# Layer norm scale as a power on GpSimd, and the squared norms of four groups in one pass of 32-column matmuls

### Which function is being tuned?

```python
def _layernorm(x, axis=-1, eps=1e-5):
    m = jnp.mean(x, axis=axis, keepdims=True)
    v = jnp.var(x, axis=axis, keepdims=True)
    return (x - m) / jnp.sqrt(v + eps)

# x: (4, 4096, 1024) float32; 16 heads of 64
xn = _layernorm(x, axis=-1)
# attention: q and k get a positional table added, causal softmax, out @ Wo
q = split_heads(xn @ Wq) + pos;  k = split_heads(xn @ Wk) + pos;  v = split_heads(xn @ Wv)
scores = where(causal, (q @ k^T) * DIM_K ** (-0.5), -max)
s = merge_heads(softmax(scores) @ v) @ Wo
# ffn, weights int32 / 127
h = silu(xn @ wg^T) * (xn @ wu^T)
g = silu(h @ wd^T)
return x + s * g
```

### What does the change do?

The scale becomes (var + eps) to the power -0.5: VectorE adds eps, GpSimd raises to the power. ScalarE's Ln and Exp for it are gone. The identity is loaded first, on the queue of the input tiles; the other constants are loaded once input tile 3 has landed. GpSimd now forms the scales between its issues of weight loads.

The squares of four groups stay in four buffers, and four matmuls of 32 columns each write their sums to the four partition quarters of one PSUM buffer; one maximum over it serves four groups. Each partition quarter then holds another group's maximum, so a further small matmul (unit "b") spreads the 12 maxima of a pair over all partitions, from which the bound is formed. A pair has 3 norm units and one "b" unit where it had 12 norm units.

```diff
@@ def pair_pieces(p, v_units):
-        norm = [(owed, None)] if owed else []
-        owed = ("n" + u[0], p, u[2])
+        if owed:
+            out[-1].append((owed, None))
+        owed = ("n", p, i // 4) if i % 4 == 3 else None
         if v_units:
-            out.append([(v_units.pop(0), None)] + norm)
-        else:
-            out[-1] += norm
-    out += [[(u, None)] for u in v_units[:1]] or [[]]
-    out[-1].append((owed, None))
+            out.append([(v_units.pop(0), None)])
+            if owed:
+                out[-1].append((owed, None))
+                owed = None
+    if owed:
+        out.append([(owed, None)])
+    out.append([(u, None) for u in v_units[:1]] + [(("b", p, 0), None)])
     out += [[(u, None)] for u in v_units[1:]]
...
@@ sync
-                for n in range(4):
-                    sync.dma_start(out=x_tile(n)[:], in_=x_rows[n]).then_inc(x_landed[n], 16)
-                for n in range(4, NT):
+                sync.dma_start(out=ident[:], in_=d["ident"]).then_inc(ident_landed, 16)
+                for n in range(NT):
...
@@ gpsimd
-                for hc in range(HC):
+                def scale_of(g, tile=None):
+
+                    cols = slice(0, 4) if tile is None else slice(tile, tile + 1)
+                    gpsimd.wait_ge(var_done, g + 4 if tile is None else tile + 1)
+                    gpsimd.tensor_tensor(rstd[g % 2][:, cols], var[g % 2][:, cols], powers[:, cols], ALU.pow
+                                         ).then_inc(rstd_done, 1)
+
+                gpsimd.dma_start(out=wgu[0][:], in_=d["wgu"][0]).then_inc(wgu_landed[0], 16)
+                gpsimd.memset(powers[:], -0.5).then_inc(powers_set, 1)
+                gpsimd.wait_ge(powers_set, 1)
+                for n in range(4):
+                    scale_of(0, n)
+                for hc in range(1, HC):
                     if hc >= 4:
                         hidden_done(hc - 4)
-                    elif hc >= 1:
+                    else:
                         gpsimd.wait_ge(x_landed[4 * hc - 1], 16)
                     gpsimd.dma_start(out=wgu[hc % 4][:], in_=d["wgu"][hc]).then_inc(wgu_landed[hc % 4], 16)
-                    if hc == 20:
+                    if hc < 4:
+                        scale_of(hc)
+                    if hc in (8, 12, 16, 20):
+                        scale_of(hc // 4 + 2)
+                    if hc == 21:
...
@@ tensor, fill
-                    elif unit[0] in ("nk", "nq"):
-                        s = NSQ[unit]
-                        tensor.wait_ge(sq_done, s + 1)
-                        tensor.matmul(dst[:], ones[:], sq[s % 2][:], start=True, stop=True
+                    elif unit[0] == "n":
+                        _, p, i = unit
+                        tensor.wait_ge(consts_landed, 48)
+                        tensor.wait_ge(sq_done, 12 * p + 4 * i + 4)
+                        for g in range(4):
+                            mm = tensor.matmul(dst[32 * g:32 * g + 32, :], ones[:, 0:32], sq[g][:],
+                                               start=True, stop=True)
+                        mm.then_inc(fill_full, 1)
+                    elif unit[0] == "b":
+                        tensor.wait_ge(spread_done, unit[1] + 1)
+                        tensor.matmul(dst[:, 0:12], ones[:], spread[:], start=True, stop=True
                                       ).then_inc(fill_full, 1)
...
@@ scalar
-                def scale_of_tile(n):
...
-                def scale_of(g):
-                    scalar.wait_ge(stats_done, 4 * (g + 1))
-                    scalar.activation(lnv[g % 2][:], mv[g % 2][:].rearrange("p (i two) -> p i two", two=2)[:, :, 1],
-                                      AF.Ln, bias=eps[:, 0:1]).then_inc(rstd_ln, 1)
-                    scalar.wait_ge(rstd_ln, g + 4)
-                    scalar.activation(rstd[g % 2][:], lnv[g % 2][:], AF.Exp, scale=-0.5).then_inc(rstd_done, 1)
...
-                for n in range(4):
-                    scale_of_tile(n)
                 for n in range(4):
                     turned_out(n)
                 for u in range(len(GU)):
-                    if u in LN_OWN:
-                        scale_of(LN_OWN[u])
                     if u in (2, 6, 12):
...
@@ vector, stats
+                    elif i == 3:
+                        vector.wait_ge(stats_done, n + 1)
+                        vector.tensor_scalar(var[g][:], mv[g][:].rearrange("p (i two) -> p i two", two=2)[:, :, 1],
+                                             1e-5, None, ALU.add).then_inc(var_done, 1)
...
@@ vector, fill
-                    elif unit[0] in ("nk", "nq"):
-                        kind, p, g = unit
+                    elif unit[0] == "n":
+                        _, p, i = unit
                         vector.wait_ge(fill_full, n + 1)
...
+                        vector.reduce_max(norm[:, i:i + 1], src[:], axis=AX.X).then_inc(fill_read, 1)
+                        if i == 2:
+                            vector.wait_ge(fill_read, n + 1)
+                            for c in range(3):
+                                op = vector.tensor_scalar(spread[:, 4 * c:4 * c + 4], sel[:], norm[:, c:c + 1],
+                                                          None, ALU.mult)
+                            op.then_inc(spread_done, 1)
+                    elif unit[0] == "b":
+                        p = unit[1]
+                        vector.wait_ge(fill_full, n + 1)
+                        vector.reduce_max(kall[:], src[:, 0:8], axis=AX.X).then_inc(kall_done, 1)
...
```

More of the change, by code:

```diff
@@ L56, in host_inputs @@
         ident=np.eye(128, dtype=bf), ones=np.ones((128, 128), dtype=bf),
-        eps=np.full((128, 1), 1e-5, np.float32),
+        sel=(np.arange(128)[:, None] == 32 * np.arange(4)[None, :]).astype(np.float32),
         wqk=np.ascontiguousarray(np.stack([columns(Wk, 128), columns(Wq, 128)], axis=2)
@@ L153 @@
 MORE = [3, 5, 11, 20, 22, 30]
-LESS = [0, 7, 13, 17, 25, 27, 29, 31, 33]
+LESS = [0, 7, 13, 17, 25, 29, 31, 33]
 FIRST = pair_pieces(0, [("v", 0, c) for c in range(NT)])
@@ L173 @@
             UNIT[_u] = len(UNIT)
[L174 to L177, removed]
 def kq_ready(p):
@@ L200, in stats_after @@
     return [4 * g + u - a for g, a in LN_AT.items() if 0 <= u - a < 4]
-def rstd_after(u):
-    return [g for g, a in LN_AT.items() if u - a == 4]
 def norm_after(u):
@@ L220, in build_program @@
             ("pos", [128, S], F32), ("masks", [128, 256], BF16), ("ident", [128, 128], BF16),
-            ("ones", [128, 128], BF16), ("eps", [128, 1], F32), ("wqk", [NP, 128, 2 * E], F32),
+            ("ones", [128, 128], BF16), ("sel", [128, 4], F32), ("wqk", [NP, 128, 2 * E], F32),
             ("wv", [NP // 2, 128, 2 * E], F32), ("wo", [E, E], F32),
@@ L262, in build_program @@
     rs = at("rs", XR + 12288, [512], F32)
-    sq = [at(f"sq{i}", XR + 14336 + 1024 * i, [512]) for i in range(2)]
+    sq = [at(f"sq{i}", a, [512]) for i, a in enumerate(
+        (XR + 14336, XR + 15360, SMALL + 1376, SMALL + 2400))]
     wqk = at("wqk_s", NB_, [2 * E])
@@ L274, in build_program @@
     bias = at("bias", SMALL + 1024, [NP * NJ], F32)
-    eps = at("eps_s", SMALL + 1152, [1], F32)
-    kmax = at("kmax", SMALL + 1184, [8], F32)
+    powers = at("powers", SMALL + 1152, [4], F32)
+    norm = at("norm", SMALL + 1184, [4], F32)
     kall = at("kall", SMALL + 1216, [1], F32)
-    qmax = at("qmax", SMALL + 1248, [NP * NJ], F32)
+    spread = at("spread", SMALL + 1248, [12])
+    sel = at("sel_s", SMALL + 1280, [4], F32)
     st = [at(f"st{i}", SMALL + 1376 + 64 * i, [12], F32) for i in range(8)]
     mv = [at(f"mv{i}", SMALL + 1888 + 32 * i, [8], F32) for i in range(2)]
-    lnv = [at(f"lnv{i}", SMALL + 1952 + 32 * i, [4], F32) for i in range(2)]
+    var = [at(f"var{i}", SMALL + 1952 + 32 * i, [4], F32) for i in range(2)]
     rstd = [at(f"rstd{i}", SMALL + 2016 + 32 * i, [4], F32) for i in range(2)]
@@ L310, in build_program @@
         turned = [pf[i][:].bitcast(BF16) for i in range(2)]
-        consts_landed, masks_landed = sem("consts_landed"), sem("masks_landed")
+        ident_landed, consts_landed = sem("ident_landed"), sem("consts_landed")
+        powers_set = sem("powers_set")
         x_landed, xr_landed = sems("x_landed", OT), sems("xr_landed", 4)
-        bn_done, stats_done, rstd_ln, rstd_done = (sem("bn_done"), sem("stats_done"),
-                                                   sem("rstd_ln"), sem("rstd_done"))
+        bn_done, stats_done, var_done, rstd_done = (sem("bn_done"), sem("stats_done"),
+                                                    sem("var_done"), sem("rstd_done"))
         xn_done, turn_done, turn_read = sem("xn_done"), sem("turn_done"), sem("turn_read")
@@ L324, in build_program @@
         fill_full, fill_read, sq_done = sem("fill_full"), sem("fill_read"), sem("sq_done")
-        kmax_done, kall_done, bias_sum, bias_min = (sem("kmax_done"), sem("kall_done"),
-                                                    sem("bias_sum"), sem("bias_min"))
```

(57 more changed lines are left out.)

### Where does the old version spend its time?

One profiled execution on the slowest core, in us unless ns is written; L12 is line 12 of the kernel. 1 busy time (PEld: TensorE's weight loads), 2 busy tenths in 40 slices (PEclk: granted clock), 3 DMA queues, 4 the chain that ended last, 5 costly groups with the idle time before them and its releaser, 6 DMA issues.

```text
span 1450.4 us, 22597 instructions; the slowest of 8 cores (1448.5 to 1450.4 us)
## 1 busy us (share of the span) xinstructions
PE 1325.1 (91%) x7264; PEld 604.9 (42%) x7264; DVE 640.4 (44%) x1376; ACT 765.4 (53%) x837; POOL 32.1 (2%) x54
## 2 busy tenths in 40 slices
PE   3589999999999999899999999999999999887997
PEld 2244444444444444454444444443444444332333
DVE  5535464554311112554454454444543544433545
ACT  2232332322111110038787787787787878888672
POOL 0000000000000002000000000000000000000000
PEclk9789999999999999999999999999999999999999
DMA  9304332315233342010000100000000000007884
GB/s 248 104 1 73 95 81 59 88 30 88 44 73 74 94 95 59 5 26 1 15 2 1 25 6 1 16 1 1 16 1 16 1 1 16 1 1 175 202 237 141
DMA packets 31245, 80.22 MB, mean 55 GB/s; under 512 B 3744, under 2 KB 3872, under 8 KB 31008
## 3 DMA queue, kind: packets, MB, share of 16 engines
q0 software_dynamic: 7520, 28.31, 11.7%
q1 hardware_dynamic: 23040, 50.34, 11.6%
q10 hardware_dynamic: 576, 0.13, 0.0%
HBM read 90.31 MB, written 16.78 MB: 74 GB/s over the span
## 4 chain that ended last, share of the span: by engine, by line
PE 82%; ACT 6%; DVE 6%; issue 5%; DMA 1%; DVEq 0%; ACTq 0%
PE sc L443 16%; PE av L541 14%; PE pf L485 10%; PE sc L520 9%; PE sc L467 8%; PE av L443 8%; PE pf L493 8%; PE pf L507 4%; ACT ex L644 4%; PE av L467 4%; DVE avs L798 1%; PE pf L500 1%; DVE vv L746 1%; DMA ones_s<-ones 1%; ACT xn L588 1%
## 5 line engine op out<-in xcount | busy, mean ns | idle before, releaser
L644 ACT ACTIVATE ex<-sc,bias 128x1024 bf16<-128x1024 f32 x544 | 578.2, 1111 | 216.5 <-PE sc L520 214.8
L541 PE MATMUL av<-ex,vv 128*128 128x512 bf16 (+3 forms) x1280 | 284.3, 348 | 20.3 <-DVE avs L798 10.6
L443 PE MATMUL sc<-xn,wgu 128*128 128x512 bf16 x1024 | 231.7, 384 | 4.0 <-ACT xn L588 4.0
L520 PE MATMUL sc<-qq,kk 64*128 64x512 bf16 (+3 forms) x1280 | 184.0, 350 | 27.5 <-ACT ex L644 24.3
L485 PE MATMUL pf<-xn,wqk_s 128*128 128x512 bf16 x768 | 194.5, 381 | 15.6 <-DVE vv L746 15.5
L541 PEld LDWEIGHTS av<-ex,vv 128*128 128x128 bf16 x1280 | 118.1, 98 | 146.5 <-issue 43.5
L443 PEld LDWEIGHTS sc<-xn,wgu 128*128 128x128 bf16 x1024 | 100.5, 99 | 125.6 <-issue 10.8
L493 PE MATMUL pf<-wv,xn 128*128 128x256 bf16 x1024 | 131.8, 273 | 5.6 <-DVE vv L746 5.6
L520 PEld LDWEIGHTS sc<-qq,kk 64*128 64x128 bf16 x1280 | 55.4, 93 | 165.3 <-issue 154.8
L443 PE MATMUL av<-xn,wgu 128*128 128x512 bf16 x512 | 118.3, 385 | 1.2 <-ACT xn L588 1.2
L467 PE MATMUL sc<-h,wd 128*128 128x512 bf16 x528 | 115.8, 379 | 0.0
(11 more groups left out here) (62 smaller groups left out, 826.4 us busy)
## 6 DMA issues: line engine op xcount, KB each, us to landing
wgu<-wgu POOLq DMA_DIRECT2D x24, 512.0 KB, 5.6
xo<-x_own SPq DMA_DIRECT2D x16, 512.0 KB, 18.6
xr<-x_oth SPq DMA_DIRECT2D x16, 512.0 KB, 5.1
g_spill<-ag SPq DMA_DIRECT2D x32, 256.0 KB, 2.4
gs<-g_spill SPq DMA_DIRECT2D x32, 256.0 KB, 6.9
xs<-x_t SPq DMA_DIRECT2D x32, 256.0 KB, 7.6
out_t<-os SPq DMA_DIRECT2D x32, 256.0 KB, 5.4
wd<-wd POOLq DMA_DIRECT2D x8, 768.0 KB, 9.0
```

The costliest lines, as they stand in the source:

```text
L443: mm = tensor.matmul(dst, wgu[hc % 4][:, first + ec * 128:first + (ec + 1) * 128], xn_group(q)[:, ec, :], start=(ec == 0), stop=(ec == EC ...
L520: mm = tensor.matmul(sc[k % 2][:, hd * 512 + c0:hd * 512 + c0 + w], kk[p % 2][hd * 64:(hd + 1) * 64, slot * 128:(slot + 1) * 128], qq[p % ...
L541: mm = tensor.matmul(av[hd][:, q0:q0 + w], vv[p % 4][:, slot, hd * 64:hd * 64 + 128], ex[k % 4][:, hd * 512 + c0:hd * 512 + c0 + w], start ...
L644: scalar.activation(ex[k % 4][:], sc[k % 2][:], AF.Exp, scale=SM, bias=bias[:, NJ * p + j:NJ * p + j + 1]).then_inc(exp_done, 1)
```

### How fast was the old version?

| what | value |
|---|---|
| time, median of 3 (lowest to highest) | 1451.86 us (1451.8 to 1452.84) |
| the profiled execution: its time, span of the slowest core | 1451.93 us, 1450.4 us |
| busy: TensorE, VectorE, ScalarE, GpSimd | 91%, 44%, 53%, 2% |
| TensorE busy, 0 to 27 us | 4.33 us |
| TensorE busy, 36 to 60 us, granted clock | 13.72 us of 24, 0.72 |
| TensorE busy, 60 to 110 us, granted clock | 37.15 us of 50, 0.86 |
| TensorE busy, 110 to 480 us | 370.00 us of 370 |
| TensorE busy, 570 to 635 us | 55.44 us of 65 |
| TensorE and ScalarE busy, 900 to 1220 us | 301.16 and 258.50 us of 320 |

### Did it help?

The kernel now needs 2.6% less time.

The changed kernel took 1415.03 us (median) against 1452.22 us: a ratio of 0.9741, 95% interval 0.9722 to 0.976. The prediction was 1413 us, range 1401 to 1427.

The account below looks back on a forecast made before the run. TensorE was taken to bound the kernel nearly everywhere, busy for 91% of the span. From 1452 us, 23 (start), 7 (first projections) and 9 (attention) were subtracted, giving 1413 us, range 1401 to 1427.

Parts of the forecast that it names:

- 23 at the start: Start: ScalarE's copies freed from the Ln and Exp, a better clock and an earlier first normalise, together 23 us less.
- 7 in the first projections: First projections, 570 to 618 us: twelve norm units of about 1.1 us become three plus one small product, 7 us less.
- 9 in attention: Attention: 84 norm matmuls costing 18 us become 21 side-by-side passes, 8 us, and seven small products, 1 us: 9 us less.
- 17 to 18 us for the two waits: Start: TensorE's two waits of 9.03 us for ScalarE's copies go, about 17 to 18 us less.
- 3 us for earlier scales and identity: Start: the first normalise waited 6.41 us for scales, held by the constants' loads; 3 us of it counted as gained.
- The clock: Start: 16 matmuls after the stall took 6.22 us at granted clock 0.72; 2 to 3 us may return.
- their running one after another: Attention: if the four 32-column matmuls run in sequence, almost none of its gain comes; total near 1424 us, chance 25%.
- The way to lose: GpSimd's power at 8 us a call, at the start and for three groups, adds some 50 us: about 1460 us.

Follow-up runs that it names:

- the changed start alone: Kernel before with the changed kernel's start (power on GpSimd, identity first, other constants later), its 12 norm matmuls a pair kept: 1434.36 us, ratio 0.9882.

### Why was the prediction right?

The change took 37.9 us off (1452.22 to 1414.32), and the prediction had said 39: 23 at the start, 7 in the first projections, 9 in attention. The traces of the slowest core give 19.2, 7.7 and 11.0. The mechanism was right in all three places. That the total came within 2 us is partly luck: the start was put 3.8 us too high and the other two together 2.7 too low.

**The main cause, half of the gain, was the order of ScalarE's instructions, not the engine that forms the scale.** ScalarE runs its program in order. Before, the Ln and Exp for the next group's scale stood ahead of the four copies of turned tiles, and they waited for that group's statistics on VectorE; TensorE could turn only two tiles and then waited 9.03 us, twice. The prediction read this from the timeline and counted 17 to 18 us for the two waits; the turns of the two groups fell from 13.3 and 13.4 to 4.6 and 4.7 us, 17.3 us together. Shown on the chip: the old kernel with nothing but the copies moved ahead of the Ln and Exp took 1433.66 us against 1452.4, and its first projection started at 550.2 us, against 569.5 before and 550.3 with the whole change. Moving the power to GpSimd was one way to get the Ln and Exp out of the copies' way; as built here, with the norms left as they were, it took 1434.36 us, no less than moving the copies.

**The other half came from the norms**, 18.7 us behind the start: with the changed start alone that part took as long as before. A norm unit is the matmul work that sums the squares for the bound. Putting three units of four matmuls and a small product where twelve units of one stood, still one matmul after another, gives 10.5 us of it (the kernel then took 1422.74 us); running the four matmuls of a unit side by side gives 8.2.

**The step that was mis-sized at the start: 3 us for earlier scales and identity.** They were worth nothing here. The first product did come 3.1 us earlier, but GpSimd, now busy with power calls of 1.03 us that each wait for VectorE, issued the second weight chunk at 19.93 us in place of 16.98, TensorE waited 3.28 us for it, and the turns of the next group began 0.25 us later than before. With that load issued ahead of the fourth power call the wait went and those turns started 2.2 us sooner; the total, 1413.07 us, is 1.25 us below the changed kernel's, within the intervals of the two.

**The clock.** The prediction let 2 to 3 us return from the granted clock, read off 16 matmuls that took 6.22 us behind the first of the two waits. The levels are 1.2 and 2.4 GHz; 16 matmuls at the upper one (granted clock 1.00, 31.85 to 35.20 us after the change) take 3.61 us. The granted clock did rise: in the stretch from 36 to 60 us from 0.72 to 0.93, from 60 to 110 us from 0.86 to 0.97. The products behind the turns of the three groups became 0.9 us shorter, 0.3 longer and 1.6 shorter, 2.2 us together. This closes the sum of the stage: 17.3 + 2.2 - 0.25 is the 19.2 us measured. The size was right, but not the place: of the 16 matmuls that the prediction named only 0.9 us came back, and the 1.6 us of the third group aren't steady. With the changed start alone the products there took 8.75 us on the slowest core at a granted clock of 0.80, in place of 7.07 at 1.00.

**First projections: 7 us predicted, 7.7 measured.** A norm unit there was counted at about 1.1 us, but 0.18 us of that is a gap that stays between a value projection and the next projection without a norm unit, so 0.9 us went with each unit. A new unit costs as much: from the end of the value projection to the next projection it is 1.10 to 1.25 us, 0.60 of it a wait for VectorE's squares. There are eight units fewer in the pair.

**Attention: 9 us predicted, 11.0 measured (12.5 as the median of the cores).** The prediction let the four 32-column matmuls run side by side in 0.38 us; they took 0.40. It gave 25% to their running one after another, with a total near 1424 us; made to do so, the kernel took 1422.74 us. That this number was met is luck: the prediction held that in sequence almost nothing would be gained in attention, having counted only TensorE's streaming time, and this error and that of the start, put 3.8 us too high, cancel. In sequence the stage still gained 703.4 - 699.2 = 4.2 us with eight fewer units for each pair: TensorE's waits for VectorE to empty a buffer ahead of a projection fell from 13.7 us in attention to 2.2. (Units, maxima and the order of the pieces changed together, so which of them freed the buffers isn't shown.) Side by side these waits are 8.6 us, since the faster unit leaves VectorE less time; so a part of what the faster matmuls save is given back there, and side by side adds 6.8 us in this stage.

**The way to lose**, a slow power on GpSimd at 8 us a call, didn't occur: a call took 1.03 us.

### What carries over to other kernels?

Where an engine waits for a copy that another engine could have done long ago, look at what stands ahead of that copy in the other engine's program and what that waits for; changing their order may give all that moving the work elsewhere gives, as here (1433.66 us in place of 1452.4 by moving two lines, 1434.36 by moving the work). When work moves onto an engine that also issues loads, look at which load now leaves later and who waits for it (here a weight chunk 2.95 us later, and TensorE 3.28 us). A sum over streams should also count the buffers: fewer units through two shared buffers gained more here than then running the matmuls side by side (10.5 against 8.2 us). And a faster piece saves time only where the work behind it can start: of three faster units in a pair, one saved nothing, because the projection behind it waited for a buffer (2.27 us with either unit).

### What did the runs show of the hardware?

- Four matmuls of 32 columns that write different partition quarters of one PSUM buffer take 0.40 us together, the same four at 128 columns and one after another 1.03 us. In attention a unit starts 0.96 to 0.98 us after the start of the value projection ahead of it when it is 32 columns wide, and 0.87 to 0.89 us when it is 128 wide: about 0.10 us more ahead of the narrow form.
- GpSimd's power of 128x4 elements took 1.03 us, and of 128x1 the same 1.03 to 1.04 us; the first call, of 128x1, took 0.58 us. On ScalarE the Ln and Exp of 128x4 took 0.30 and 0.20 us, and 1.28 us for each load of a table ahead of them.
